# ScalarE makes the leading parts of the expert weights in every slot; VectorE only subtracts

### What is the reference?

```python
logits = xt @ Wr + br
top_p, top_idx = jax.lax.top_k(softmax(logits), 2)
weights = top_p / top_p.sum(-1, keepdims=True)
xn = layernorm(xt)
xe = xn[None] * ln_g[:, None] + ln_b[:, None]
h = gelu(einsum('end,edh->enh', xe, W1) + b1[:, None])   # D 256, H 1024
y = einsum('enh,ehd->end', h, W2) + b2[:, None]
out = (weights[:, :, None] * chosen(y, top_idx)).sum(1)
```

### What was edited?

ScalarE gets a loop of its own. After the eight gelus of a slot it waits for the two weight loads of the next slot and copies both raw matrices into `w1_top` and `w2_top`, in every slot, whether the expert is new or not; in slots with the same expert the copy writes the same values again. VectorE loses its two casts and keeps the subtractions, in new slots only. TensorE and SyncE wait for ScalarE's counts (`w1_cut`, `w2_cut`) besides VectorE's.

```diff
@@ SyncE, slot
-                        sp.wait_ge(w1_split[1 - b], 2 * (i + b))
-                        sp.wait_ge(w2_split[1 - b], 2 * (i + b))
+                        sp.wait_ge(w1_split[1 - b], i + b)
+                        sp.wait_ge(w2_split[1 - b], i + b)
+                        sp.wait_ge(w1_cut, q)
+                        sp.wait_ge(w2_cut, q)
                         sp.sem_inc(sp_waited, 1)
@@ ScalarE
+                def cut_weights(q, i, b):
+                    act.wait_ge(w1_loaded[b], 16 * (i + 1))
+                    nc.scalar.activation(w1_top[:, b, :, :].rearrange("p k f -> p (k f)"), w1_raw[:, :, :].rearrange("p k f -> p (k f)"),
+                                         ACT.Copy).then_inc(w1_cut, 1)
+                    act.wait_ge(w2_loaded[b], 16 * (i + 1))
+                    nc.scalar.activation(w2_top[:, b, :, :].rearrange("p c d -> p (c d)"), w2_raw[:, :, :].rearrange("p c d -> p (c d)"),
+                                         ACT.Copy).then_inc(w2_cut, 1)
+
-                def slot(q, i, b, new):
+                def slot(q, i, b, following=True):
...
+                    if following:
+                        cut_weights(q + 1, i + b, 1 - b)
+
+                cut_weights(0, 0, 0)
+                cut_weights(1, 0, 1)
+                slot(0, 0, 0, following=False)
+                slot(1, 0, 1)
...
@@ TensorE, slot
-                    pe.wait_ge(w1_split[b], 2 * i + 2)
+                    pe.wait_ge(w1_cut, q + 1)
+                    pe.wait_ge(w1_split[b], i + 1)
...
-                    pe.wait_ge(w2_split[b], 2 * i + 2)
+                    pe.wait_ge(w2_cut, q + 1)
+                    pe.wait_ge(w2_split[b], i + 1)
@@ VectorE, split_weights
                     def fresh():
-                        dve.wait_ge(w1_loaded[b], 16 * (i + 1))
-                        cut_top(w1_top[:, b, :, :], w1_raw[:, :, :]).then_inc(w1_split[b], 1)
-                        dve.wait_ge(w1_split[b], 2 * i + 1)
+                        dve.wait_ge(w1_cut, q + 1)
                         cut_rest(nc.vector, w1_rest[:, b, :, :], w1_raw[:, :, :], w1_top[:, b, :, :]).then_inc(w1_split[b], 1)
                         between()
-                        dve.wait_ge(w2_loaded[b], 16 * (i + 1))
-                        cut_top(w2_top[:, b, :, :], w2_raw[:, :, :]).then_inc(w2_split[b], 1)
-                        dve.wait_ge(w2_split[b], 2 * i + 1)
+                        dve.wait_ge(w2_cut, q + 1)
                         cut_rest(nc.vector, w2_rest[:, b, :, :], w2_raw[:, :, :], w2_top[:, b, :, :]).then_inc(w2_split[b], 1)
```

More of the change, by code:

```diff
@@ L1542, in gat_moe @@
             w2_split = [sem(f"w2_split{b}") for b in range(2)]
+            w1_cut = sem("w1_cut")
+            w2_cut = sem("w2_cut")
             xT_made = sem("xeT_made")
@@ L1665, in slot @@
                                              bias=prm_sb[:, b, c:c + 1]).then_inc(gelu_done, 1)
-                slots(act, slot)
+                    if following:
[4 more added lines that the diff above has]
+                slot(1, 0, 1)
+                with act.Fori(1, SLOTS // 2 - 1) as i:
+                    for b in range(2):
+                        slot(2 * i + b, i, b)
+                i = SLOTS // 2 - 1
+                slot(2 * i, i, 0)
+                slot(2 * i + 1, i, 1, following=False)
             @block.tensor
@@ L1746, in fresh @@
                     def fresh():
-                        dve.wait_ge(w1_loaded[b], 16 * (i + 1))
-                        cut_top(w1_top[:, b, :, :], w1_raw[:, :, :]).then_inc(w1_split[b], 1)
-                        dve.wait_ge(w1_split[b], 2 * i + 1)
+                        dve.wait_ge(w1_cut, q + 1)
                         cut_rest(nc.vector, w1_rest[:, b, :, :], w1_raw[:, :, :], w1_top[:, b, :, :]).then_inc(w1_split[b], 1)
                         between()
-                        dve.wait_ge(w2_loaded[b], 16 * (i + 1))
-                        cut_top(w2_top[:, b, :, :], w2_raw[:, :, :]).then_inc(w2_split[b], 1)
-                        dve.wait_ge(w2_split[b], 2 * i + 1)
+                        dve.wait_ge(w2_cut, q + 1)
                         cut_rest(nc.vector, w2_rest[:, b, :, :], w2_raw[:, :, :], w2_top[:, b, :, :]).then_inc(w2_split[b], 1)
                     def same():
-                        dve.wait_ge(w1_loaded[b], 16 * (i + 1))
-                        dve.sem_inc(w1_split[b], 2)
+                        dve.sem_inc(w1_split[b], 1)
                         between()
-                        dve.wait_ge(w2_loaded[b], 16 * (i + 1))
-                        dve.sem_inc(w2_split[b], 2)
+                        dve.sem_inc(w2_split[b], 1)
                     on_new_expert(dve, experts_of(dve, q, new), fresh, same)
```

### Where does the old version spend its time?

The page is one execution under the profiler, slowest core; times in us unless marked ns, Lnnn a source line. Parts: engine busy times, 40 slices in busy tenths (PEclk is TensorE's granted clock), DMA queues, the critical chain, the costliest instruction groups (busy, mean ns, idle before and its releaser), DMA issues. The chain is left out here.

```text
span 2127.0 us, 54133 instructions
## 1 busy us (share of the span) xinstructions
PE 1649.7 (78%) x15576; PEld 1481.7 (70%) x15576; DVE 1665.7 (78%) x4686; ACT 974.6 (46%) x2451; POOL 1161.5 (55%) x1182
## 2 busy tenths in 40 slices
PE   0083788878888788878888485398999989998898
PEld 0072667667777676767776384398999989998898
DVE  8773788878898898879888896668777777777775
ACT  0022777767776776767776154222222223221222
POOL 0225777777777777777776000145454555455554
PEclk9996798989898988989898755699999999999999
DMA  6323444444444444444443434324334342434422
GB/s 160 23 92 100 114 112 115 113 114 113 115 113 114 115 114 112 114 114 112 114 114 95 140 102 122 104 71 134 118 96 118 97 139 77 123 93 139 144 72 47
DMA packets 236493, 230.79 MB, mean 109 GB/s; under 512 B 139946, under 2 KB 195393, under 8 KB 236222
## 3 DMA queue, kind: packets, MB, share of 16 engines
q0 software_dynamic: 53760, 148.33, 25.4%
q1 hardware_dynamic: 143582, 79.21, 13.8%
q10 hardware_dynamic: 38912, 0.50, 1.0%
HBM read 194.80 MB, written 35.79 MB: 108 GB/s over the span
## 5 line engine op out<-in xcount | busy, mean ns | idle before, releaser
L756 POOL DMA_INDIRECT big<-table,edge_src x784 | 741.9, 946 | 244.9 <-issue 236.1
L855 PE MATMUL sum_ps<-wrow,onehot 128*128 128x260 f32 x1952 | 553.4, 433 | 141.0 <-DVE wrow L960 141.0
L855 PEld LDWEIGHTS sum_ps<-wrow,onehot 128*128 128x128 f32 x1952 | 396.9, 214 | 212.6 <-issue 116.4
L1664 ACT ACTIVATE hid<-hid_ps,prm_sb 128x256 f32<-128x256 f32 x448 | 188.4, 472 | 575.0 <-PE hid_ps L1676 551.8
L1674 PE MATMUL hid_ps<-xe_top,w_top 128*128 128x256 f32 x896 | 265.3, 296 | 66.1 <-DVE w_rest L1583 50.2
L960 DVE SCALAR_TENSOR_TENSOR wrow<-weight_ps,big 128x1040 f32<-128x1040 f32 x244 | 294.8, 1229 | 6.7 <-ACT weight_ps L840 6.6
L798 ACT ACTIVATE dist<-iota_row,minus 128x128 bf16<-128x128 f32 x976 | 290.8, 386 | 0.6 <-DVE minus L989 0.5
L1674 PE MATMUL y_ps<-w_top,hid_top 128*128 128x256 f32 x896 | 256.4, 286 | 3.8 <-DVE hid_rest L1583 3.0
L1620 POOL DMA_INDIRECT xin<-xr,from_row x112 | 130.5, 1166 | 235.8 <-POOLq L1103 189.8
L1675 PE MATMUL hid_ps<-xe_top,w_rest 128*128 128x256 f32 x896 | 259.0, 289 | 0.0
L1676 PE MATMUL hid_ps<-xe_rest,w_top 128*128 128x256 f32 x896 | 258.7, 289 | 0.0
(11 more groups left out here) (256 smaller groups left out, 2802.7 us busy)
## 6 DMA issues: line engine op xcount, KB each, us to landing
big<-in_L_ffn_W SPq DMA_DIRECT2D x32, 1024.0 KB, 7.5
big<-table,edge_src POOLq DMA_INDIRECT x784
b_sb<-in_L_ffn_b SPq DMA_DIRECT2D x56, 128.0 KB, 3.0
big<-in_x SPq DMA_DIRECT2D x9, 768.0 KB, 12.3
table<-hx SPq DMA_DIRECT2D x24, 264.0 KB, 2.2
xr<-xn SPq DMA_DIRECT2D x6, 903.0 KB
big<-in_x SPq DMA_DIRECT2D x6, 896.0 KB, 10.3
out_x<-big SPq DMA_DIRECT2D x6, 896.0 KB
```

Source lines behind the costliest of these rows:

```text
L756: pool.indirect_dma_start(chunks_in[:, c % PLACES_IN, t, :], None, table, bass.IndirectOffsetOnAxis(ap=src_all[:, c, t:t + 1].bitcast(U32) ...
L855: last = nc.tensor.matmul(sum_ps[:, j % 2, 0:ROW], onehot[:, b, j, t, :], wrow[:, j, t, :, :].rearrange("p h c -> p (h c)"), start=(t == 0 ...
L1664: nc.scalar.activation(hid[:, (c // 2) % 2, c % 2, :], hid_ps[:, c // 2, (c % 2) * TOK:(c % 2 + 1) * TOK], ACT.Gelu, bias=prm_sb[:, b, c:c ...
```

### How long did it take before?

| | us |
|---|---|
| median of 3 runs (lowest, highest) | 2131.22 (2128.12, 2131.44) |
| the profiled execution: its own time, and its span | 2128.77, 2127.0 |
| granted TensorE clock, mean of the span | 0.887 |
| busy: TensorE (PE), VectorE (DVE), ScalarE (ACT) | 1649.7, 1665.7, 974.6 |
| 56 slots, from about 1370 us to the end: the stretch, and in it PE, DVE, ACT busy | 757.0, 688.2, 562.3, 188.4 |

### Faster or slower?

Run time went down by 0.75%.

The changed kernel takes 2113.67 us (median of 4 runs, 2111.88 to 2116.00) against 2130.27 us of the kernel before, run beside it: 16.6 us less, a ratio of 0.9925 with a 95% interval of 0.9911 to 0.9938. The profiled execution took 2112.2 us, with a span of 2110.5.

What follows compares the result with a forecast made beforehand. TensorE bounds ordinary slots; VectorE's weight splits stand behind the excess at seven expert changes. Seven pairs at about 3 us give 21, the first two slots perhaps 1 more: 2109 us, 8 in 10 between 2096 and 2121.

Steps and rivals of the forecast that it cites:

- ordinary slots neither gain nor lose: In slots keeping their expert, ScalarE rests some 7 us between gelus, so two copies totalling 3.8 us fit.
- The fear that changing between gelu and copy costs something: In all 56 slots TensorE might wait for gelus; at 0.5 us each about 2138 us; chance of slower 0.06.
- its size, 21 us or 3 us each: At the expert changes, a pair of new slots gains about 3 us from earlier subtractions, seven pairs 21.
- the account of the gathered rows: Second new slot: accumulation's rows come only about 1.2 us sooner; second subtraction gains 2.5 us where that binds, else 3.3.
- both casts counted alike, 1.2 us each: Each new slot's two splits lose a 1.23 us cast; the first slot's subtractions come 1.2 and 2.5 us earlier.
- ScalarE's copy is exposed in the second new slot: Second new slot: 1.9 us copy delays subtraction to 1462.0 instead of 1464.2, a gain of 2.2 us rather than 3.7.
- The first two slots: At the kernel's start, two slots whose weights are split serially give perhaps 1 us more.
- The clock: In the shortened gaps, a better clock would come on top of the gain; little was put on it.

### Why was the prediction right or wrong?

The change gained 16.6 us (2130.3 to 2113.7). The gain lies in the seven expert changes, each three slots long, of which two bring new weights. Its main cause: in such a slot TensorE stands still until VectorE has made the remainder of the first weight matrix, and with the cast taken away from in front of that subtraction these 14 waits fell from 50.2 to 31.7 us. Of the 18.5 us, 6.0 came back as longer waits for the remainder of the gelu's results (3.0 to 9.0 us). With only the first matrix's copy moved to ScalarE the kernel took 2120.3 us, 12.0 us less than before; with only the second's, 2128.4 us, 2.2 us less and by its interval (0.9975 to 1.0003) perhaps nothing.

Point by point:

- That ordinary slots neither gain nor lose was right. ScalarE's two copies took 1.92 and 1.91 us (estimated at 1.9), in a rest of some 7 us, and the 33 slots outside the expert changes took 396.1 us against 395.9. The fear that changing between gelu and copy costs something did not come true: the trace has one table load, ahead of the first slot's gelus, and none behind it. This agrees with the Trainium skill, "ScalarE: Activation LUTs", section "Table sets: the hidden batching unit": copy is in every table set.
- That the gain lies in the seven expert changes was right, and its size, 21 us or 3 us each, too high: 16.7 us. What failed is the account of the gathered rows, the earlier results that the accumulation between the two weight matrices needs. For the first new slot it put no wait for them: both subtractions would come 1.2 and 2.5 us sooner. The second one came 2.1 to 2.7 us sooner in three changes, and in the four others within 0.1 us of where it was, as VectorE's wait for the rows, at most 0.7 us before, became 2.7 to 3.3. For the second new slot it had the rows come 1.2 us sooner, from a wait of 2.05 us in change 1; there the wait went, and in those four changes it was 2.0 to 2.1 us. In all, these waits grew from 7.1 to 22.1 us. The three spared changes gained 4.0 us each on average, the four others 1.2. That the time fell into the stated range, 2096 to 2121 us, is partly luck: three changes did better than the 3 us foreseen and four worse.
- What held them up: a gather that GpSimd began to issue while VectorE ran a weight subtraction (2.29 us) was not over until 0.82 to 0.90 us behind that subtraction's end, while one begun as little as 0.07 us ahead of a subtraction took the usual 1 us. Before, the 1.23 us cast stood at this place, and an issue caught in it was let go between the two instructions. The change took away the short instruction and put the long one there. Four runs bear this out: with the subtraction issued in two halves the changed kernel took 2103.3 us, 10.4 us less; the same halves in the kernel before brought nothing (2133.5 us against 2132.4); and with gathers that read the kernel's input instead of the earlier results, and so needn't wait for the scatter (which leaves a part out of the result), the change was worth 26.2 us, 2126.8 to 2100.6. This agrees with the Trainium skill, "SBUF — State Buffer", section "Who interferes with whom": an instruction of VectorE with two inputs in SBUF contends with a GpSimd instruction that reads SBUF. That the shared ports are the reason is not shown here.
- That both casts counted alike, 1.2 us each as parts of VectorE's serial work, was wrong in the first new slot. The second matrix's cast alone buys little there, since TensorE, held up by the first matrix, delivers the gelus' input no sooner: with that copy alone moved, VectorE waited 1.09 us for gelus behind the 1.22 us it saved.
- That ScalarE's copy is exposed in the second new slot was wrong. The prediction had the weights there at 1460.1 us and the subtraction waiting until 1462.0 for 1.9 us of copying. In change 1 the copy began at 1458.68 and ended 1.5 us ahead of the subtraction. That started at 1462.12 because VectorE itself was there no sooner: it had waited 0.9 us for gelus, and 1.38 us passed in which the profile shows no wait, as before. In all seven changes this idle time was 1.37 or 1.38 us in both new slots, so no copy was exposed in any of them. That the start was foreseen to 0.1 us is luck: two wrong places cancel.
- The first two slots gave nothing (the second one's accumulation began at 1399.72 us before and at 1399.66 after), where 1 us was expected. The clock, on which the prediction put little, gave a little: TensorE was busy for 658.2 us of the slots' stretch instead of 661.5 for the same matmuls.

### What carries over to other kernels?

An instruction taken off an engine also uncovers the next one: ask which other engine was waiting behind the old one, and whether the new neighbour is longer. Where GpSimd issues indirect transfers that somebody waits for, try breaking long two-input instructions of VectorE into pieces; here two halves bought 10.4 us for 32 more instructions, and nothing in the kernel before, where a shorter instruction stood in front. And of two equal pieces of work moved off a busy engine, the one that a waiting TensorE stands behind carried most, 12.0 of 16.6 us; move each alone to see which.

### What did the runs show of the hardware?

TensorE's granted clock fell more often behind long waits than behind short ones. Windows of the kernel before, then of the one after: the 4 us up to the end of a wait for `w_rest`, then steps of 2 us.

```profile
1528.81:1532.81 4.00, 0.75 (x7) 0.54 (x5) 3.52 (x3) 0.00 (x0) 3.39 (x3) 1.00 0.35 91
1532.81:1534.81 2.00, 1.87 (x12) 1.88 (x12) 1.43 (x4) 0.00 (x0) 1.70 (x2) 0.73 0.34 84
1534.81:1536.81 2.00, 2.00 (x11) 2.00 (x11) 1.97 (x3) 0.84 (x2) 1.18 (x2) 0.50 0.39 107
```

```profile
1851.67:1855.67 4.00, 1.99 (x17) 1.78 (x16) 2.60 (x5) 2.12 (x2) 3.39 (x3) 1.00 0.38 114
1855.67:1857.67 2.00, 1.76 (x15) 1.77 (x16) 1.77 (x5) 0.02 (x1) 1.70 (x2) 1.00 0.21 54
1857.67:1859.67 2.00, 2.00 (x20) 2.00 (x20) 2.00 (x2) 1.56 (x4) 1.58 (x2) 1.00 0.49 119
```

Before, TensorE stood still for 3.4 to 3.9 us ahead of each new slot, and behind 13 of the 14 waits the clock then fell to 0.50 (1.2 GHz; 11 matmuls lie in the window of 2 us above). After, it stood still for 2.1 to 2.4 us, and the clock fell behind 8 of the 14; elsewhere it stayed at 1.00 (20 matmuls in the window above). The length of the wait doesn't decide it alone: after the change the clock fell behind waits of 2.13 and 2.41 us and stayed behind others of 2.12 and 2.41.

Also not expected: a subtraction of VectorE holds up an issue of GpSimd that begins inside it and not one that began 0.07 us earlier. And a held issue goes on in the gap between two of VectorE's instructions, though it is only a few hundredths of a microsecond long (cast until 1530.49, subtraction from 1530.52, and the issue over at 1531.32 in the kernel before).
